# Folding the up biases of a mixture of experts into its weights: constant feature 127 instead of bias products

## The chip, the cores and the metric

The kernel runs on one core of one Trainium2 chip. The metric is the device time of one execution in microseconds, as the median of the runs. Times inside the program are counted from the start of the profiled execution's span.

## What is computed

One transformer layer on 4 x 512 tokens of 128 features: cross attention with 16 heads on 77 context rows, then a mixture of 8 experts, of which each token takes the best 2, and a shared expert that every token takes. Both parts work on a layer norm without scale and shift and are added to their input:

```python
x = x + xattn(layernorm(x), ctx, ...)
n = layernorm(x)
scores = softmax(n @ gate_w.T)            # 8 experts
idx = top_k(scores + gate_b, 2)           # weight of an expert: its score
def expert(n, w1, b1, w3, b3, w2, b2):    # 128 -> 176 -> 128
    h = silu((n @ w1 + b1) * (n @ w3 + b3))
    return h @ w2 + b2
x = x + sum_over_chosen(score * expert_e(n)) + shared_expert(n)
```

A layer norm without scale has features that sum to zero over the 128 of a token.

## The kernel before

The program is written out by hand for each engine, with semaphores between them. Every engine executes its own list in order, and so does SP's queue of transfers.

**Attention** (about 0 to 120 us). The 16 tiles of 128 tokens (4 batches of 4) run through a loop of slots i = 0 to 17. In slot i TensorE makes the scores of tile i (`logits`, line 959), VectorE takes the maxima and subtracts them (lines 605 to 613), ScalarE exponentiates (`exps`, line 456), TensorE transposes the probabilities (`turn_probs`, line 972), ScalarE moves them out of PSUM (`move_pt`, line 464), and TensorE multiplies with the values (`weigh`, line 991). Between these stand, batch by batch and one or two batches behind, the output projection, the second layer norm (`normalise2`, line 474, which writes the normalised rows to `xpa`), the router (`router`, line 1026, on TensorE, `router_softmax`, `choose`, `places` on VectorE, `break_ties` and `split_scores` on POOL) and the sending of rows to their expert's region in device memory (`send`, lines 360 and 362, indirect scatters on POOL). `second_copy` on POOL (line 331) makes the copy of the rows for the second chosen expert.

**Experts** (about 120 us to the end). The steps j = 0 to 27 each take two blocks of 128 rows: 8 shared steps read `xpa` directly and 20 pair steps load blocks from device memory. A step is `turn_block` (transposes, line 1068), `up` (lines 1091 and 1092), `turn_h` (line 1103) and `down` (lines 1116 and 1117) on TensorE, with moves and nonlinear parts on ScalarE (lines 499, 505, 511, 517) and VectorE (lines 773, 779, 787, and 796 or 802). TensorE's list for iteration j is turn_block(j+1), up(j), turn_h(j-1), down(j-2). The last batch's router stands between the first six steps. The results of a pair step are scattered by POOL (line 369), and at the end SP loads them and VectorE adds them.

**The up biases.** `up(j)` makes two products per block that accumulate: a bias product of 33 rows, `bias_rows` (ones in rows 0 and 32) with `b_st` (upper and lower parts of the biases in rows 0 and 32, so that the reduced format f32r loses nothing), and the product of the turned block with `w_up_sb`, 352 columns wide. `b_st` is prepared in slots 8, 10 and 12: SP loads a third of the biases to `stg`, ScalarE copies it in f32r (`upper_biases`, line 487), VectorE subtracts to get the lower part (`lower_biases`, line 768).

**The down weights.** In slot 6 ScalarE halves them in place (`small_weights`, lines 490 to 493); it waits for the three transfers of `w2_in`:

```python
act.wait_ge(w2_in, 48)
act.activation(w2a_sb[:, :], w2a_sb[:, :], ACT.Copy, scale=0.5).then_inc(w2_half, 1)
```

**SP's queue.** After the pieces of the value matrix SP issues, in this order, the router's weights, the three transfers of the down weights (w2a, w2b, b2), a fill of 528 KB inside device memory, the up weights and the biases (lines 250 to 257).

Of the kernel before, what the change touches and what calls it, by code (L numbers as in the profile page):

```python
# [8 lines left out]
E, HID = 8, 176  # L9
# [19 lines left out]
CH = 3 * UV  # L29
ROW = P + 4  # L30
# [23 lines left out]
C_EB = C_ON + P  # L54
# [13 lines left out]
def build(nc, x, ctx_t, w_q, w_kv, w_out, gate_wt, w_up, b_up, w2a, w2b, b2, vecs, consts, fill, out, xs, zs):  # L68
# [7 lines left out]
    with st:  # L76
# [14 lines left out]
        bias_rows = sb("bias_rows", P, f32r)  # L91
        stg = [sb(f"stg{i}", CH) for i in range(2)]
        w_up_sb = sb("w_up_sb", (E + 1) * UV)
        b_st = sb("b_st", (E + 1) * UV, f32r)
# [79 lines left out]
        stg_in = [sem(f"stg_in{i}") for i in range(2)]  # L174
        pads, w_his, b_los, w2_half = sem("pads"), sem("w_his"), sem("b_los"), sem("w2_half")
# [39 lines left out]
        N_STG = 3  # L215
        QUERY_SLOTS = [2, 5, 9]
        BIAS_SLOTS = [8, 10, 12]
# [4 lines left out]
        def _(sp):  # L222
# [16 lines left out]
            def stage(k):  # L239
                if k == 2:  # L240
                    sp.wait_ge(b_los, 1)
                sp.dma_start(stg[k % 2][0:33, :], b_up[:, k * CH:(k + 1) * CH]).then_inc(stg_in[k % 2], 16)

# [6 lines left out]
            sp.dma_start(gw_sb[:, :], gate_wt).then_inc(gw_in, 16)  # L250
            sp.dma_start(w2a_sb[:, :], w2a).then_inc(w2_in, 16)
# [3 lines left out]
            sp.dma_start(w_up_sb[:, :], w_up).then_inc(w_up_in, 16)  # L255
            for k in range(N_STG):
                stage(k)
# [31 lines left out]
        def _(pool):  # L289
# [37 lines left out]

            def second_copy(b):
                pool.wait_ge(xn2_ready, NT * (b + 1))
                tiles = slice(b * NT, (b + 1) * NT)  # L330
                pool.tensor_copy(xpb3[:, tiles, 0:P], xpa3[:, tiles, 0:P]).then_inc(xpb_ready, 1)
# [20 lines left out]
            def send(b, tiles):  # L352
                if tiles[0] == 0:
                    pool.wait_ge(pads, 9)
# [53 lines left out]
            keys(3)  # L408
            break_ties(0)
# [22 lines left out]
        def _(act):  # L432
# [52 lines left out]
            def upper_biases(k):  # L485
                act.wait_ge(stg_in[k % 2], 16 * (k // 2 + 1))
                act.activation(b_st[0:33, k * CH:(k + 1) * CH], stg[k % 2][0:33, :], ACT.Copy).then_inc(w_his, 1)

            def small_weights():
# [3 lines left out]
                act.activation(bias_rows[:, :], cst[:, C_ON:C_ON + P], ACT.Copy).then_inc(w2_half, 1)  # L493
# [32 lines left out]
            for i in range(NI + 2):  # L526
# [22 lines left out]
                if i in BIAS_SLOTS:  # L549
                    upper_biases(BIAS_SLOTS.index(i))  # L550
# [20 lines left out]
        def _(dve):  # L571
# [193 lines left out]
            def lower_biases(k):  # L765
                cols = slice(k * CH, (k + 1) * CH)
                dve.wait_ge(w_his, k + 1)
                dve.tensor_tensor(b_st[32:33, cols], stg[k % 2][32:33, :], b_st[32:33, cols].bitcast(f32),
                                  ALU.subtract).then_inc(b_los, 1)

# [10 lines left out]
            def gate(j):  # L781
# [3 lines left out]
                else:  # L785
                    dve.wait_ge(pads, 11)
# [43 lines left out]
            for i in range(NI + 2):  # L830
# [32 lines left out]
                if i in BIAS_SLOTS:  # L863
                    lower_biases(BIAS_SLOTS.index(i))
# [44 lines left out]
        def _(pe):  # L909
# [338 lines left out]
```

## Time and profile before

| | us |
|---|---|
| runs | 304.08, 299.59, 302.93 |
| median | 302.93 |
| profiled execution | 299.48 |
| its span | 297.7 |
| busy in the span: TensorE, VectorE, ScalarE, POOL | 238.2, 159.1, 111.6, 112.0 |

The span is the stretch between the first and the last instruction that the profile shows. Busy time of an engine says little by itself: a stage is set by the chain of work in it, which the profile follows back from the last instruction. All instants below are in this span.

### The profile page before, as it was taken

To read this page: it belongs to the slowest core of one execution; us is meant where nothing else is said; L and a number is where in the kernel's file an instruction comes from. 1 tells how busy PE (TensorE), PEld (TensorE's weight loads), DVE (VectorE), ACT (ScalarE), POOL (GpSimd) and SP (SyncE) were. 2 spreads that over 40 slices of the span, in tenths; PEclk is the share of its full clock that TensorE was granted. 3 is DMA by queue.
4 is the path that set the end of the run, shared out by engine and by line. 5 is a ranking of instruction groups with operands and counts; after the bars stand their busy time and mean duration, and the time that the engine had idled before them with its cause. 6 is when DMAs were issued, how large, how long until landed. Compare 5 with 4: busy or idle time off the path is not lost.

```text
span 297.7 us, 4383 instructions
## 1 busy us (share of the span) xinstructions
PE 238.2 (80%) x1391; PEld 170.7 (57%) x1391; DVE 159.1 (53%) x385; ACT 111.6 (38%) x221; POOL 112.0 (38%) x134
## 2 busy tenths in 40 slices
PE   2639989789677969898989329999999999999600
PEld 1427878678566958565655215665665656656400
DVE  4498897959796891464168302424424334334116
ACT  0418565964464444335021102433434424333000
POOL 2797340221037426711452700023353443534610
PEclk9999999999899797997586757999999999999655
DMA  7101017500001000100010332001221212201157
GB/s 201 60 4 15 6 8 222 221 18 3 0 0 49 27 3 27 45 2 0 24 49 10 104 78 77 9 11 54 63 63 47 71 49 62 72 19 37 35 177 264
DMA packets 18446, 17.02 MB, mean 57 GB/s; under 512 B 7764, under 2 KB 15572, under 8 KB 18280
## 3 DMA queue, kind: packets, MB, share of 16 engines
q1 hardware_dynamic: 15733, 11.94, 14.2%
q0 software_dynamic: 2304, 4.79, 4.9%
q8 instruction: 12, 0.20, 0.3%
q14 instruction: 10, 0.08, 0.1%
q10 hardware_dynamic: 387, 0.01, 0.1%
HBM read 10.74 MB, written 6.91 MB: 59 GB/s over the span
## 4 chain that ended last, share of the span: by engine, by line
PE 52%; DVE 21%; issue 8%; DMA 6%; ACT 6%; POOL 4%; SPq 1%; POOLq 0%; DVEq 0%
PE ps_lg L1092 14%; PE ps_m L1117 7%; PE ps_lg L1091 6%; DVE mx L609 6%; DVE lg L613 6%; PE ps_m L1116 5%; PE ps_m L991 5%; PE ps_t L1103 4%; PE ps_lg L1068 3%; DMA vw<-zs 2%; DVE lg L605 2%; PE ps_t L972 2%; ACT lg L456 2%; POOL zs L369 1%; POOL xs L360 1%
## 5 line engine op out<-in xcount | busy, mean ns | idle before, releaser
L369 POOL DMA_INDIRECT zs<-vw,x_all x40 | 38.4, 960 | 73.5 <-DVE vw L802 67.4
L773 DVE TENSOR_TENSOR lg<-ps_lg,lg 128x352 f32<-128x352 f32 x28 | 14.7, 524 | 78.6 <-ACT lg L505 78.6
L1092 PE MATMUL ps_lg<-w_up_sb,xbt 128*128 (+1 forms) x112 | 52.9, 556 | 0.0
L991 PE MATMUL ps_m<-vw,pt 128*128 128x99 f32 (+1 forms) x320 | 42.5, 293 | 4.9 <-DVE x_all L622 4.8
L991 PEld LDWEIGHTS ps_m<-vw,pt 128*128 128x128 f32 x320 | 41.3, 208 | 7.3 <-issue 5.2
L505 ACT ACTIVATE lg<-ps_lg 128x352 f32<-128x352 f32 x28 | 13.0, 464 | 59.8 <-PE ps_lg L1092 59.8
L456 ACT ACTIVATE lg<-lg 128x1232 f32<-128x1232 f32 x16 | 19.7, 1231 | 35.3 <-DVE lg L613 35.3
L972 PE MATMUL ps_t<-cst,lg 128*128 128x128 f32 x160 | 25.1, 292 | 8.1 <-ACT lg L456 4.4
L1117 PE MATMUL ps_m<-w2b_sb,pt 49*128 (+1 forms) x112 | 28.8, 339 | 0.0
L464 ACT ACTIVATE pt<-ps_t 128x512 f32<-128x512 f32 (+1 forms) x48 | 23.2, 516 | 9.6 <-PE ps_t L972 9.6
L1116 PE MATMUL ps_m<-w2a_sb,pt 128*128 (+1 forms) x112 | 26.3, 318 | 0.7 <-DVE vw L802 0.7
L972 PEld LDWEIGHTS ps_t<-cst,lg 128*128 128x128 f32 x160 | 18.9, 151 | 12.1 <-ACT lg L456 6.7
L1091 PE MATMUL ps_lg<-b_st,bias_rows 33*128 (+1 forms) x56 | 25.3, 453 | 0.3 <-ACT xbt L499 0.3
L1092 PEld LDWEIGHTS ps_lg<-w_up_sb,xbt 128*128 128x128 f32 x112 | 18.1, 203 | 10.5 <-issue 10.5
L499 ACT ACTIVATE xbt<-ps_lg 128x256 f32<-128x256 f32 x28 | 10.6, 383 | 35.5 <-PE ps_lg L1068 35.5
L360 POOL DMA_INDIRECT xs<-xpa,idx_a x16 | 15.8, 990 | 18.6 <-DVE xpa L733 14.4
L1091 PEld LDWEIGHTS ps_lg<-b_st,bias_rows 33*128 33x128 f32 x56 | 10.9, 196 | 20.6 <-issue 20.6
L291 POOL TENSOR_TENSOR rstd<-veps,mhalf 128x4 f32<-128x4 f32 x8 | 8.2, 1030 | 36.1 <-DVE veps L639 23.1
L1117 PEld LDWEIGHTS ps_m<-w2b_sb,pt 49*128 49x128 f32 x112 | 17.5, 196 | 7.3 <-issue 1.1
L1116 PEld LDWEIGHTS ps_m<-w2a_sb,pt 128*128 128x128 f32 x112 | 18.1, 203 | 4.6 <-issue 1.3
L1103 PEld LDWEIGHTS ps_t<-cst,h_sb 128*128 128x128 f32 x112 | 15.4, 154 | 8.4 <-issue 5.7
L1103 PE MATMUL ps_t<-cst,h_sb 128*128 128x128 f32 x112 | 18.6, 294 | 0.3 <-DVE h_sb L787 0.3
(154 smaller groups left out, 353.5 us busy)
## 6 DMA issues: line engine op xcount, KB each, us to landing
x_all<-xs SPq DMA_DIRECT2D x40, 66.0 KB, 1.9
vw<-zs SPq DMA_DIRECT2D x4, 512.0 KB, 5.8
w_up_sb<-w_up SPq DMA_DIRECT2D x1, 1584.0 KB, 10.3
out<-acc SPq DMA_DIRECT2D x4, 256.0 KB, 2.4
x_all<-x SPq DMA_DIRECT2D x1, 768.0 KB, 6.1
zs<-vw,x_all POOLq DMA_INDIRECT x40, 2.3
w2a_sb<-w2a SPq DMA_DIRECT2D x1, 576.0 KB
xs<-fill SPq DMA_DIRECT2D x1, 528.0 KB, 5.9
```

The lines of the kernel that those rows point to most:

```text
L360: pool.indirect_dma_start(xs, bass.IndirectOffsetOnAxis(ap=idx_a[:, i:i + 1].bitcast(u32), axis=0), xpa[:, i * ROW:(i + 1) * ROW], None).t ...
L369: pool.indirect_dma_start(zs, bass.IndirectOffsetOnAxis(ap=xblk[k][:, i * ROW + P:i * ROW + P + 1].bitcast(u32), axis=0), yo[k][:, i * D:( ...
L456: act.activation(lg[i % 2][:, 0:HZ], lg[i % 2][:, 0:HZ], ACT.Exp).then_inc(exp_done, 1)
L464: act.activation(pt[i % 2][:, g * BANK:g * BANK + cols], t_bank(k)[:, 0:cols], ACT.Copy).then_inc(pt_moved, 1)
L609: dve.tensor_reduce(m, src, AX, ALU.max).then_inc(mx_ready, 1)
L972: last = pe.transpose(tile_of(t_bank(k), c - 4 * g), tile_of(lg[i % 2], c), ident)
L991: last = pe.matmul(ps_m[:, o + w0:o + w1], tile_of(pt[i % 2], c), vw[:, v0 + w0:v0 + w1], start=(c == 0), stop=(c == NZC - 1))
L1091: pe.matmul(dst, bias_rows[0:33, :], b_st[0:33, cols], start=True, stop=False)
L1092: last = pe.matmul(dst, tile_of(xbt[j % 2], i), w_up_sb[:, cols], start=False, stop=True)
L1103: last = pe.transpose(tile_of(t_bank(n // 2), n % 2), tile_of(h_sb[j % 2], n), ident)
L1116: pe.matmul(dst, tile_of(ht[j % 2], 2 * i), w2a_sb[:, cols], start=True, stop=False)
L1117: last = pe.matmul(dst, tile_of(ht[j % 2], 2 * i + 1)[0:HB + 1, :], w2b_sb[0:HB + 1, cols], start=False, stop=True)
```

## The change

Feature 127 of each normalised row is no longer stored; the column holds the constant 1 (written once by POOL into `xpa` and `xpb`). Since the features sum to zero, feature 127 is minus the sum of the others, so row 127 of a weight matrix is subtracted from the rows 0 to 126 on the chip, and row 127 of the weights is then free for the biases. For the up weights the host sends `w_up` with the bias in row 127 and a second array `up_last` of the same size, 128 x 3168, with the old last row repeated (and zero in row 127); POOL subtracts the two in three pieces. The router's weights are treated in the same way, with zero in row 127. The bias products and all that prepared them (`bias_rows`, `b_st`, `stg`, lines 487, 493, 768) are gone. `normalise2` writes 127 columns, `second_copy` copies 127.

```diff
+            sp.dma_start(gw_last_sb[:, :], gate_last).then_inc(gw_in, 16)
+            sp.dma_start(w_up_sb[:, :], w_up).then_inc(w_up_in, 16)
+            sp.dma_start(up_last_sb[:, :], up_last).then_inc(w_up_in, 16)
             sp.dma_start(w2a_sb[:, :], w2a).then_inc(w2_in, 16)
             sp.dma_start(w2b_sb[0:HB, :], w2b).then_inc(w2_in, 16)
             sp.dma_start(w2b_sb[HB:HB + 1, :], b2).then_inc(w2_in, 16)
             sp.dma_start(xs[DEAD:DEAD + E * P, :], fill[E * P:2 * E * P, :]).then_inc(dead_in, 16)
-            sp.dma_start(w_up_sb[:, :], w_up).then_inc(w_up_in, 16)
-            for k in range(N_STG):
-                stage(k)
...
+            def fold_weights():
+                pool.wait_ge(gw_in, 32)
+                pool.tensor_tensor(gw_sb[:, :], gw_sb[:, :], gw_last_sb[:, :], ALU.subtract).then_inc(gw_folded, 1)
+                pool.wait_ge(w_up_in, 32)
+                for k in range(N_FOLD):
+                    cols = slice(k * CH, (k + 1) * CH)
+                    pool.tensor_tensor(w_up_sb[:, cols], w_up_sb[:, cols], up_last_sb[:, cols], ALU.subtract).then_inc(up_folded, 1)
...
-                pool.tensor_copy(xpb3[:, tiles, 0:P], xpa3[:, tiles, 0:P]).then_inc(xpb_ready, 1)
+                pool.tensor_copy(xpb3[:, tiles, 0:F1], xpa3[:, tiles, 0:F1]).then_inc(xpb_ready, 1)
...
+                pool.memset(a[:, :, F1:P], 1.0).then_inc(pads, 1)
...
             keys(3)
+            fold_weights()
             break_ties(0)
...
-                    act.activation(xpa[:, i * ROW:i * ROW + P], tile_of(acc, i), ACT.Identity,
+                    act.activation(xpa[:, i * ROW:i * ROW + F1], tile_of(acc, i)[:, 0:F1], ACT.Identity,
...
-                act.activation(bias_rows[:, :], cst[:, C_ON:C_ON + P], ACT.Copy).then_inc(w2_half, 1)
...
-                if i in BIAS_SLOTS:
-                    upper_biases(BIAS_SLOTS.index(i))
...
-                if i in BIAS_SLOTS:
-                    lower_biases(BIAS_SLOTS.index(i))
...
-                    pe.wait_ge(gw_in, 16)
+                    pe.wait_ge(gw_folded, 1)
...
-                    pe.wait_ge(w_up_in, 16)
-                    pe.wait_ge(b_los, N_STG)
-                    pe.wait_ge(w2_half, 3)
+                    pe.wait_ge(up_folded, N_FOLD)
+                    pe.wait_ge(w2_half, 2)
...
-                    pe.matmul(dst, bias_rows[0:33, :], b_st[0:33, cols], start=True, stop=False)
-                    last = pe.matmul(dst, tile_of(xbt[j % 2], i), w_up_sb[:, cols], start=False, stop=True)
+                    last = pe.matmul(dst, tile_of(xbt[j % 2], i), w_up_sb[:, cols], start=True, stop=True)
```

The first place where instructions move is SP's queue, from the router's weights to the wait for the tables. Before:

```order
L250 DMA gw_sb<-gate_wt 128x8
L251 DMA w2a_sb<-w2a 128x1152
L252 DMA w2b_sb<-w2b 48x1152
L253 DMA w2b_sb<-b 1x1152
L254 DMA xs<-fill 16x8448
L255 DMA w_up_sb<-w_up 128x3168
L242 DMA stg<-b_up 33x1056 x3
```

In the changed kernel (its own line numbers), the same place:

```order
L242 DMA gw_sb<-gate_wt 128x8
L243 DMA gw_last_sb<-gate_last 128x8
L244 DMA w_up_sb<-w_up 128x3168
L245 DMA up_last_sb<-up_last 128x3168
L246 DMA w2a_sb<-w2a 128x1152
L247 DMA w2b_sb<-w2b 48x1152
L248 DMA w2b_sb<-b 1x1152
L249 DMA xs<-fill 16x8448
```

The up weights and the new array of their size now stand ahead of the three transfers of the down weights, and the bias transfers are gone.

The second place is POOL's list around the last keys (`kb_hi`, `kb_lo`) and the first tie-breaking (`ceq`, `cgt`). Before:

```order
L331 COPY xpb<-xpa 128x4x128
L302 TENSOR_TENSOR kb_hi<-k_hi,cst 128x308
L302 TENSOR_TENSOR kb_lo<-k_lo,cst 128x308
L337 TENSOR_TENSOR ceq<-ceq,cst 128x256
L339 TENSOR_TENSOR cgt<-cgt,ceq 128x256
```

In the changed kernel:

```order
L331 COPY xpb<-xpa 128x4x127
L294 TENSOR_TENSOR kb_hi<-k_hi,cst 128x308
L294 TENSOR_TENSOR kb_lo<-k_lo,cst 128x308
L322 TENSOR_TENSOR gw_sb<-gw_sb,gw_last_sb 128x8
L326 TENSOR_TENSOR w_up_sb<-w_up_sb,up_last_sb 128x1056 x3
L337 TENSOR_TENSOR ceq<-ceq,cst 128x256
L339 TENSOR_TENSOR cgt<-cgt,ceq 128x256
```

The four subtractions of the fold have come between the last keys and the first tie-breaking; all else on POOL keeps its order.

## Rows read from the trace of the kernel before

**Rows 1.** The page: its head, and TensorE's granted clock in 40 slices, in tenths.
```profile
span 297.7 us, 4383 instructions
...
PEclk9999999999899797997586757999999999999655
```

**Rows 2.** The chain that ended last, shares of the span by engine, tile and line.
```profile
by line: PE ps_lg L1092 14.4%; issue 7.9%; PE ps_m L1117 7.0%; PE ps_lg L1091 6.3%; DVE mx L609 5.7%; DVE lg L613 5.5%; PE ps_m L1116 5.4%; PE ps_m L991 5.1%; PE ps_t L1103 3.9%; PE ps_lg L1068 3.0%; DMA vw<-zs 2.4%; DVE lg L605 1.9%; PE ps
```

**Rows 3.** Timeline of TensorE, pair stage: start us, duration us, engine, line, operation, count, [idle before].
```profile
176.65 0.66 PE L1068 MATMUL ps_lg<-cst,x_all 128*128 128x128 f32 x2 [10.21 <-DMA x_all<-xs]
...
183.58 0.44 PE L1068 MATMUL ps_lg<-cst,x_all 128*128 128x128 f32 x2
...
188.15 0.44 PE L1068 MATMUL ps_lg<-cst,x_all 128*128 128x128 f32 x2
188.52 0.42 PE L1091 MATMUL ps_lg<-b_st,bias_rows 33*128 x1
188.87 0.86 PE L1092 MATMUL ps_lg<-w_up_sb,xbt 128*128 x2
...
192.71 0.44 PE L1068 MATMUL ps_lg<-cst,x_all 128*128 128x128 f32 x2
```

**Rows 4.** Windows: us; busy (count) of TensorE, its weight loads, VectorE, ScalarE, POOL; clock, DMA, GB/s.
```profile
220.00:240.00 20.00, 20.00 (x88) 12.09 (x86) 7.59 (x18) 7.19 (x17) 8.41 (x9) 1.00 0.20 55
```

**Rows 5.** The chain between 118 and 182 us, shares of that window.
```profile
by line: PE ps_lg L1092 17.7%; issue 17.0%; PE ps_lg L1091 7.4%; POOL xs L360 6.0%; PE ps_m L1117 5.4%; POOL xs L362 5.0%; PE ps_t L1103 4.4%; DMA xs<-xpb,idx_b 4.2%; PE ps_m L1116 4.1%; PE ps_x L1026 4.0%; PE ps_m L991 3.6%; PE ps_lg L1068
```

**Rows 6.** Timeline of POOL: the first scatter of the last batch's rows.
```profile
161.62 0.96 POOL L360 DMA_INDIRECT xs<-xpa,idx_a  x1 [7.11 <-DVE xpa L733]
```

**Rows 7.** Groups by line: operation, shapes, count | busy us, mean ns | idle before.
```profile
L768 DVE TENSOR_TENSOR b_st<-stg,b_st 1x1056 fp32r<-1x1056 f32 x3 | 3.7, 1248 | 7.1 <-ACT b_st L487 7.1
```

**Rows 8.** Timeline of TensorE and VectorE around slots 8, 10 and 12.
```profile
63.19 0.31 PE L959 MATMUL ps_lg<-kb_hi,q_lo 32*128 32x308 f32 x4
...
65.92 1.43 DVE L609 TENSOR_REDUCE mx<-ps_lg 128x16 f32<-128x1232 f32 x1
...
75.81 0.17 DVE L693 CAST carry<-held 128x8 bf16<-128x8 f32 x1
...
78.81 0.26 DVE L620 RECIPROCAL rden<-ps_m 128x16 f32<-128x16 f32 x1
...
91.53 0.31 PE L959 MATMUL ps_lg<-kb_hi,q_lo 32*128 32x308 f32 x4
...
94.72 1.43 DVE L609 TENSOR_REDUCE mx<-ps_lg 128x16 f32<-128x1232 f32 x1
```

**Rows 9.** Timeline of SP's queue: issues of the weights.
```profile
46.25 0.42 SPq L251 DMA_DIRECT2D w2a_sb<-w2a  x1
...
47.19 0.28 SPq L253 DMA_DIRECT2D w2b_sb<-b  x1
...
48.23 0.58 SPq L255 DMA_DIRECT2D w_up_sb<-w_up  x1
```

**Rows 10.** Timeline of ScalarE: the halving of the down weights in slot 6.
```profile
51.59 1.16 ACT L491 ACTIVATE w2a_sb<-w2a_sb 128x1152 f32<-128x1152 f32 x1 [1.58 <-DMA w2b_sb<-b]
```

**Rows 11.** DMA issues: size, us from issue to landing.
```profile
w_up_sb<-w_up SPq DMA_DIRECT2D x1, 1584.0 KB, 10.3
...
w2a_sb<-w2a SPq DMA_DIRECT2D x1, 576.0 KB
```

**Rows 12.** Windows: one microsecond while the up weights moved.
```profile
53.00:54.00 1.00, 1.00 (x12) 1.00 (x11) 0.96 (x2) 1.00 (x3) 0.68 (x1) 1.00 0.99 418
```

**Rows 13.** Timeline of POOL and VectorE: subtractions, keys beside VectorE, first tie-breaking.
```profile
41.34 1.04 POOL L323 TENSOR_TENSOR x_all<-x_all,mv 128x512 f32<-128x512 f32 x1
...
59.25 1.88 DVE L613 TENSOR_TENSOR lg<-lg,mx 128x1232 f32<-128x1232 f32 x1
59.78 1.90 POOL L302 TENSOR_TENSOR kb_lo<-k_lo,cst 128x308 fp32r<-128x308 f32 x1
...
72.24 0.64 POOL L337 TENSOR_TENSOR ceq<-ceq,cst 128x256 f32<-128x256 f32 x1 [10.55 <-DVE cgt L678]
```

More of the change, by code:

```diff
@@ L29 @@
 CH = 3 * UV
+F1 = D - 1
 ROW = P + 4
@@ L53 @@
 C_ON = C_U + P
-C_EB = C_ON + P
+C_EB = C_ON
 C_J = C_EB + E
@@ L65, with build @@
 V_END = V_GB + E
-def build(nc, x, ctx_t, w_q, w_kv, w_out, gate_wt, w_up, b_up, w2a, w2b, b2, vecs, consts, fill, out, xs, zs):
+def build(nc, x, ctx_t, w_q, w_kv, w_out, gate_wt, gate_last, w_up, up_last, w2a, w2b, b2, vecs, consts, fill, out, xs, zs):
     f32, f32r, bf16 = mybir.dt.float32, mybir.dt.float32r, mybir.dt.bfloat16
@@ L90, in build @@
         upper_b, ones_b = sb("upper_b", P, bf16), sb("ones_b", P, bf16)
[L91 to L94, printed above, removed]
+        w_up_sb, up_last_sb = sb("w_up_sb", (E + 1) * UV), sb("up_last_sb", (E + 1) * UV)
+        gw_last_sb = sb("gw_last_sb", E)
         w2a_sb, w2b_sb = sb("w2a_sb", (E + 1) * D), sb("w2b_sb", (E + 1) * D)
@@ L173, in build @@
         gw_in, w2_in, dead_in, fill_in = sem("gw_in"), sem("w2_in"), sem("dead_in"), sem("fill_in")
-        stg_in = [sem(f"stg_in{i}") for i in range(2)]
-        pads, w_his, b_los, w2_half = sem("pads"), sem("w_his"), sem("b_los"), sem("w2_half")
+        pads, up_folded, gw_folded, w2_half = sem("pads"), sem("up_folded"), sem("gw_folded"), sem("w2_half")
         rank_consts = sem("rank_consts")
@@ L213, in build @@
         fin_a, fin_ready, out_done = sem("fin_a"), sem("fin_ready"), sem("out_done")
-        N_STG = 3
+        N_FOLD = 3
         QUERY_SLOTS = [2, 5, 9]
-        BIAS_SLOTS = [8, 10, 12]
         block = st.enter_context(nc.Block())
@@ L237, in place_values @@
                                  src[r0 - h * Z:r1 - h * Z, :, h * HD:(h + 1) * HD]).then_inc(done, 16)
[L239 to L242, printed above, removed]
             sp.wait_ge(v_moved, 1)
@@ L353, in send @@
                 if tiles[0] == 0:
-                    pool.wait_ge(pads, 9)
+                    pool.wait_ge(pads, 11)
                     pool.wait_ge(idx_ready, 2 * (b + 1))
@@ L483, in router_exp @@
                 act.activation(ge[:, :], ge[:, :], ACT.Exp).then_inc(gexp_ready, 1)
-            def upper_biases(k):
-                act.wait_ge(stg_in[k % 2], 16 * (k // 2 + 1))
-                act.activation(b_st[0:33, k * CH:(k + 1) * CH], stg[k % 2][0:33, :], ACT.Copy).then_inc(w_his, 1)
             def small_weights():
@@ L763, in tables @@
                                          ALU.mult, ALU.add).then_inc(tab_ready, 1)
[L765 to L769, printed above, removed]
             def p_step(j):
@@ L785, in gate @@
                 else:
-                    dve.wait_ge(pads, 11)
+                    dve.wait_ge(pads, 13)
                 dve.scalar_tensor_tensor(two(h_sb[j % 2][:, :])[:, :, 0:HID], two(t_sb[j % 2]), 1.0, two(p_sb[j % 2]),
@@ L1195 @@
     w_up = w_up.transpose(1, 0, 2).reshape(D, (E + 1) * UV)
+    up_last = np.broadcast_to(w_up[D - 1], (D, (E + 1) * UV)).copy()
+    up_last[D - 1] = 0
     b_row = np.concatenate([experts(a["L0_ffn_b1"], a["L0_ffn_sb1"]), experts(a["L0_ffn_b3"], a["L0_ffn_sb3"])], axis=1).reshape(-1)
-    b_up = np.zeros((33, (E + 1) * UV), f)
-    b_up[0] = b_row
-    b_up[32] = b_row
+    w_up[D - 1] = b_row
     w2 = experts(a["L0_ffn_w2"], a["L0_ffn_sw2"]).transpose(1, 0, 2).reshape(HID, (E + 1) * D)
@@ L1211 @@
     token = (np.arange(NI)[None, :] * P + np.arange(P)[:, None]).astype(np.int32)
-    ones_rows = np.zeros((P, P), f)
-    ones_rows[0] = 1
-    ones_rows[32] = 1
     consts = np.concatenate([
@@ L1221 @@
         np.triu(np.ones((P, P), f), 1),
-        ones_rows,
         everywhere(np.arange(E) * CAP),
@@ L1235 @@
         "x": x, "ctx_t": ctx_t, "w_q": a["L0_xattn_w_q"], "w_kv": a["L0_xattn_w_kv"], "w_out": a["L0_xattn_w_out"],
-        "gate_wt": a["L0_ffn_gate_w"].T, "w_up": w_up, "b_up": b_up, "w2a": w2[0:P], "w2b": w2[P:HID], "b2": b2,
+        "gate_wt": a["L0_ffn_gate_w"].T, "gate_last": np.broadcast_to(a["L0_ffn_gate_w"].T[D - 1], (P, E)),
+        "w_up": w_up, "up_last": up_last, "w2a": w2[0:P], "w2b": w2[P:HID], "b2": b2,
         "vecs": vecs, "consts": consts, "fill": fill,
```

## Prediction

> **What bounds the kernel now.** I read the page's activity slices first, then the chain that ended last, then the timeline of each stretch in which the chain passes through something the diff touches.
>
> The span is 297.7 us [rows 1]; the profiled execution took 299.48 us, so 1.8 us lie outside the span. TensorE's granted clock is at or near full speed (2.4 GHz) in most slices and at or near half (digits 5 and 6, 1.2 GHz) in some of the middle ones and at the end [rows 1]. In the chain of waits TensorE carries the most, and the bias products of line 1091 alone carry 6.3% of the span, 18.8 us [rows 2]. So they are not hidden work: the chain passes through them.
>
> In the pair stage (20 steps, from 176.65 us on) one step lasts 4.56 us from turning one block to turning the next (188.15 to 192.71), and in it TensorE goes from operation to operation without idle time: turn at 188.15, bias product at 188.52, expert product at 188.87 [rows 3]. The first step, after 10.21 us without work, took 6.93 us (176.65 to 183.58) [rows 3]: it ran at the lower clock. In 20 us of this stage TensorE was busy for 20.00, VectorE for 7.59, ScalarE for 7.19 and POOL for 8.41, at the full clock [rows 4]. Before that stage the chain goes through the shared expert's steps and the last router, which end in the last eight scatters of rows on POOL [rows 5, 6]; POOL sat idle 7.11 us before these, so they wait for what comes before.
>
> In the attention stage VectorE and the hand-offs between engines bound. There the old bias preparation stands in line in three slots: 3 VectorE subtractions of 1.25 us each, before which VectorE sat idle 7.1 us in all for ScalarE's copies [rows 7].
>
> **What the change takes away.** Each removed product costs what its place in the row of starts shows: 188.87 - 188.52 = 0.35 us [rows 3], two per step. In the pair stage that is 20 x 0.70 = 14.0 us. The first step has them at the lower clock, so it gives a little more; I take 14.2. Nothing else is late there at once: per step of 4.56 us the busiest other engine, POOL, works 4.56 x 8.41 / 20 = 1.9 us, VectorE 1.7 [rows 4], half of the new 3.86 us. Bounds: 7 us, if one of the two gaps stays because the weight load of the next product now shows; 15.3 us, the chain's 18.8 less the next term.
>
> In the window from 118 to 182 us the chain has 7.4% of 64 us, 4.7 us, in bias products [rows 5]. Two of them, at the lower clock, belong to the first pair step (1.2 us). That leaves 3.5 us for the shared stage. Bounds 2 to 5, since a part falls where the router's small VectorE work may be what is waited for.
>
> In the attention slots I ask what is late next once copy and subtraction are gone. Slot 8: VectorE's next maximum (65.92) needs scores that TensorE finished at 63.50 [rows 8]; with 0.3 us for the router's new wait below it starts at 63.85, 2.0 us earlier. Slot 10: the next reciprocal (78.81) could follow the end of the carry cast at 75.98, 2.8 us earlier. Slot 12: the maximum at 94.72 needs scores finished at 91.84, 2.8 us earlier [rows 8]. Sum 7.6 us. Floor: the 3.7 us of the subtractions; ceiling: these plus the idle time before them, 3.7 + 7.1 = 10.8 [rows 7].
>
> **What it adds or moves.** The largest added cost is one that the diff does not name: the order of the transfers on SP's queue. ScalarE's small_weights stands in slot 6 as before and waits for all three parts of the down weights. Before, these were issued at 46.25 to 47.19, ahead of the up weights (48.23) [rows 9], and ScalarE still waited 1.58 us for them, until 51.59 [rows 10]. Now 2 x 1584 KB stand in front of them. ScalarE executes in order: behind the waiting instruction stand the moves of the probabilities out of PSUM and the next exponential, TensorE's next transposes wait for these, and the whole attention loop stops. When does it go on? In front of its release lie 3168 + 576 + 221 = 3965 KB [rows 11], issued from 46.7 on. At the rate of the best stretch, 418 GB/s or 408 KB/us [rows 12], that takes 9.7 us, to 56.4. At the mean pace of the old queue (w2a issued at 46.25, w_up landed at 48.23 + 10.3 = 58.5; 2909 KB with the 528 KB fill in 12.3 us, 237 KB/us) it takes 16.7 us, to 63.4. I take the middle, 59.9: ScalarE waits 8.3 us longer. The dropped copy of the ones rows gives 0.2 back: +8.1 us. Bounds: +1.6 (the down weights are served beside the others, and only their later issue counts) to +11.8.
>
> TensorE will have idled for some 8 us then. After the 10.21 us of rows 3 the low clock cost 2.36 us in a step that was TensorE's alone; here VectorE's work is in line too, so I take 0.5 (0 to 2.4).
>
> The folding on POOL: one 128x8 and three 128x1056 subtractions. The trace has no such shape; the nearest is the 128x512 subtraction at 1.04 us [rows 13], so 1056 columns cost an estimated 2.15 us and the three 6.4 us. They stand behind the last keys (59.78 + 1.90 = 61.7, both times in the old frame) and in front of break_ties, for which POOL sat idle 10.55 us until 72.24 [rows 13]. The fold ends at 61.95 + 6.4 = 68.4, still before break_ties is due (70.2 after slot 8's gain). So POOL's idle time hides it: cost 0, except that the first router product waits for the small fold (0.3 us, counted above). Without that cover VectorE's choose would wait, and all attention behind it. Upper bound: the keys beside a VectorE operation took 1.90 us for 308 columns; at that pace a piece takes 6.5 us, the fold ends at 81.5 instead of the 70.2 at which break_ties is due; VectorE's maximum of 1.43 us in between hides a part, and choose comes 10 us late.
>
> The Trainium skill, SBUF — State Buffer, section "SBUF: two separate sides", says why such a pair slows: the shared pair of ports is an exclusive lock, and a VectorE instruction with two SBUF inputs and a GpSimd instruction exclude each other for a whole instruction. The trace agrees: line 613 with both inputs in SBUF took 1.88 us there, the keys 1.90 [rows 13]. By that rule no fold piece is slowed throughout; at most VectorE's four router operations with two SBUF inputs each wait for one piece, if the fold is still running then.
>
> The rest costs nothing I can see: 127 for 128 columns, two small memsets in POOL's slack, a smaller constant table, up weights that land long before the shared steps begin (after 118 us).
>
> **Sum.** 299.48 + 8.1 + 0.5 - 7.6 - 3.5 - 14.2 = 282.8 us on the profiled execution's footing, 5.6% less. That execution is close to the lowest of the runs (299.59); their median is 302.93, 1.2% above it, which would make 286. I predict 284 for the median.
>
> **Rivals.**
> *Transfers side by side.* If the down weights do not queue behind the up weights, the wait grows by 1.6 instead of 8.3 us: 277. For it: they landed before, while a fill and the up weights were already moving. Against: one queue issues them all.
> *The fold is late.* VectorE waits for break_ties, +10 us: 292 on the profiled footing. For it: the 1.90 us keys. Against: VectorE's long operations read PSUM in that stretch.
> *The clock.* With fewer products TensorE idles more between the shared steps and keeps the low clock longer. The step of 6.93 us shows 2.4 us per such stretch; two more make 288. Against: the pair stage has no idle time.
> *A gap stays in each pair step.* The next weight load shows: 7 us less gain, 290. Against: TensorE's other products follow one another without such gaps.
> *Slower.* The place is ScalarE's wait in slot 6. Its price grows one to one with the landing, and the whole gain is gone if the weights land at 59.9 + 16.7 = 76.6, which is 3965 KB in 29.9 us, 133 KB/us; at 100 KB/us it is 86.4 and 309 us. Against: even the tail-laden mean was 237.
>
> **How the numbers follow.** Chances: forecast 0.52, side by side 0.14, fold late 0.12, clock 0.10, gap stays 0.08, slower 0.04. The range 276 to 293 takes in the first rivals and both footings, with the 309 left out. A measurement can tell about 2% from no change here, so faster by that is below 296.9: nearly all of the cases but the slower one and the end of the fold's, 0.92; within 2% 0.05; slower 0.03.
>
> **What would show it.** Pair steps of 3.86 us, without line 1091; ScalarE's wait before the scaling of w2a near 10 us, released by the down weights' transfer; TensorE idle meanwhile and at 1.2 GHz behind it; three POOL subtractions near 2.15 us that end before break_ties' inputs; no VectorE wait of 3.0, 1.6 and 2.5 us in slots 8, 10, 12. I am wrong if the pair step stays above 4.2 us, if ScalarE's wait stays under 4 us, or if VectorE's rank sum (choose) waits for POOL.

## The result, and the profile after

Four runs of the changed kernel took 270.25, 267.82, 268.67 and 270.58 us, median 269.46; four of the kernel before, beside them, had a median of 303.50. The ratio is 0.891 (95% interval 0.881 to 0.902); here and below a ratio leaves out runs that took over 1.5% longer than the fastest of the same kernel. The prediction was 284 us with a range of 276 to 293: the direction was right, and the time lies below the range. The profiled execution took 270.25 us, its span is 268.4.

The page's clock slices (against [rows 1]), and its chain by line (against [rows 2]):

```profile
PEclk9999999995999799959979865599999999999655
...
SPq L233 13%; PE ps_lg L1077 12%; PE ps_m L1102 8%; PE ps_m L1101 6%; PE ps_m L978 5%; PE ps_t L1088 4%; DMA w2b_sb<-b 4%; PE ps_lg L1055 3%; DVE lg L608 3%; DVE mx L604 3%; DMA vw<-zs 2%; PE ps_t L959 2%; DMA vec<-vecs 2%; ACT xpa L476 2%; PE ps_x L899 1%
```

The bias products are out of the chain, and something new is in it: a transfer, of the last part of the down weights (`w2b_sb<-b`), behind the issues that stand ahead of it in SP's queue (`SPq L233` are those of the value matrix's pieces). That is the wait on ScalarE that the prediction named. The tenth slice (60 to 67 us) shows the half clock behind it.

**The pair stage.** TensorE's timeline, columns as in [rows 3]: the first pair step, and a step at the full clock.

```profile
171.77 0.66 PE L1055 MATMUL ps_lg<-cst,x_all 128*128 128x128 f32 x2 [11.88 <-DMA x_all<-xs]
...
177.16 0.44 PE L1055 MATMUL ps_lg<-cst,x_all 128*128 128x128 f32 x2
...
184.09 0.44 PE L1055 MATMUL ps_lg<-cst,x_all 128*128 128x128 f32 x2
184.36 1.35 PE L1077 MATMUL ps_lg<-w_up_sb,xbt 128*128 x4
185.55 0.60 PE L1088 MATMUL ps_t<-cst,h_sb 128*128 128x128 f32 x4
...
187.55 0.44 PE L1055 MATMUL ps_lg<-cst,x_all 128*128 128x128 f32 x2
```

The step lasts 187.55 - 184.09 = 3.46 us where 3.86 was forecast and 4.56 was before. Read the expert products by their starts. Before, the first took 189.66 - 188.87 = 0.79 us, bias product excluded [rows 3, and the load of 189.66 below], the second 190.71 - 190.01 = 0.70:

```profile
190.01 0.86 PE L1092 MATMUL ps_lg<-w_up_sb,xbt 128*128 x2
190.71 0.60 PE L1103 MATMUL ps_t<-cst,h_sb 128*128 128x128 f32 x4
```

Now four matrix instructions, two products, take 185.55 - 184.36 = 1.19 us, 0.59 a product. So not only the bias products went: what stands behind them became shorter too. Their weight loads point to why. TensorE's weight loads (the engine PEld) before, in the step of [rows 3]:

```profile
188.51 0.18 PEld L1091 LDWEIGHTS ps_lg<-b_st,bias_rows 33*128 33x128 f32 x1 [0.17 <-issue]
188.87 0.30 PEld L1092 LDWEIGHTS ps_lg<-w_up_sb,xbt 128*128 128x128 f32 x2 [0.17 <-issue]
189.66 0.18 PEld L1091 LDWEIGHTS ps_lg<-b_st,bias_rows 33*128 33x128 f32 x1 [0.49 <-issue]
```

and after:

```profile
184.25 0.89 PEld L1077 LDWEIGHTS ps_lg<-w_up_sb,xbt 128*128 128x128 f32 x4
```

Before, each load starts at the instant at which its own product starts (188.87 and 188.87), after a stretch of no loading: the load is not hidden behind the product ahead of it. After, the load starts at 184.25, 0.11 us before its product. The kernel before showed this in rows that the prediction did not look at.

In the 20 us from 200 to 220 TensorE is still the one that is always busy (20.00); VectorE, ScalarE and POOL are busy for 10.30, 9.80 and 10.89 us, 29 to 36% more than in [rows 4].

**ScalarE's wait.** SP's queue and ScalarE, against [rows 9, 10], and TensorE behind it:

```profile
47.45 0.43 SPq L244 DMA_DIRECT2D w_up_sb<-w_up  x1
...
48.40 0.43 SPq L246 DMA_DIRECT2D w2a_sb<-w2a  x1
```
```profile
60.54 1.16 ACT L489 ACTIVATE w2a_sb<-w2a_sb 128x1152 f32<-128x1152 f32 x1 [9.79 <-DMA w2b_sb<-b]
```
```profile
63.29 0.69 PE L959 MATMUL ps_t<-cst,lg 128*128 128x128 f32 x2 [8.19 <-ACT pt L466]
```

The wait is 9.79 us against 1.58, 8.2 us longer, and it ends at 60.54 (forecast: 59.9, 8.3 us longer). TensorE idles 8.19 us, and it comes back at the lower level, 1.2 GHz: the windows (columns as in [rows 4]) show a granted clock of 0.50 where it worked again, and 1.00 from 67 us.

```profile
63.00:66.00 3.00, 2.71 (x19) 2.07 (x20) 0.90 (x1) 3.00 (x7) 0.00 (x0) 0.50 0.03 8
67.00:70.00 3.00, 3.00 (x30) 3.00 (x28) 2.96 (x3) 1.11 (x4) 3.00 (x5) 1.00 0.00 0
```

**The fold.** POOL's timeline, against [rows 13]:

```profile
68.59 1.40 POOL L322 TENSOR_TENSOR gw_sb<-gw_sb,gw_last_sb 128x8 f32<-128x8 f32 x1
69.96 7.22 POOL L326 TENSOR_TENSOR w_up_sb<-w_up_sb,up_last_sb 128x1056 f32<-128x1056 f32 x3
78.43 0.64 POOL L337 TENSOR_TENSOR ceq<-ceq,cst 128x256 f32<-128x256 f32 x1 [1.25 <-DVE cgt L673]
```

The three pieces take 2.4 us each (forecast 2.15), end at 77.2, and break_ties then still waits 1.25 us for VectorE: the fold is over before its result could hold anything up.

### The profile page after: what moved, and what is told of

Its sections match the earlier page's. It is cut to its first block, busy times and chain, and to the rows that moved or that the text cites. A ratio compares the mean times of both kernels' runs of the same rounds, so it can differ in the third digit from the quotient of the medians.

```text
span 268.4 us, 4228 instructions
## 1 busy us (share of the span) xinstructions
PE 202.6 (75%) x1335; PEld 160.2 (60%) x1335; DVE 155.1 (58%) x382; ACT 109.3 (41%) x217; POOL 119.4 (44%) x140
## 4 chain that ended last, share of the span: by engine, by line
PE 45%; SPq 15%; DVE 11%; DMA 10%; issue 8%; ACT 5%; POOL 5%; POOLq 0%; DVEq 0%; ACTq 0%
SPq L233 13%; PE ps_lg L1077 12%; PE ps_m L1102 8%; PE ps_m L1101 6%; PE ps_m L978 5%; PE ps_t L1088 4%; DMA w2b_sb<-b 4%; PE ps_lg L1055 3%; DVE lg L608 3%; DVE mx L604 3%; DMA vw<-zs 2%; PE ps_t L959 2%; DMA vec<-vecs 2%; ACT xpa L476 2%; PE ps_x L899 1%
## 5 line engine op out<-in xcount | busy, mean ns | idle before, releaser
L978 PE MATMUL ps_m<-vw,pt 128*128 128x99 f32 (+1 forms) x320 | 41.7, 289 | 0.1
L1077 PE MATMUL ps_lg<-w_up_sb,xbt 128*128 (+1 forms) x112 | 40.8, 490 | 0.3 <-ACT xbt L496 0.3
L959 PE MATMUL ps_t<-cst,lg 128*128 128x128 f32 x160 | 25.9, 298 | 15.6 <-ACT pt L466 8.2
L959 PEld LDWEIGHTS ps_t<-cst,lg 128*128 128x128 f32 x160 | 19.5, 154 | 19.6 <-ACT pt L466 8.6
L1102 PE MATMUL ps_m<-w2b_sb,pt 49*128 (+1 forms) x112 | 28.2, 333 | 0.0
L1077 PEld LDWEIGHTS ps_lg<-w_up_sb,xbt 128*128 128x128 f32 x112 | 20.2, 201 | 7.2 <-issue 1.6
L604 DVE TENSOR_REDUCE mx<-ps_lg 128x16 f32<-128x1232 f32 x12 | 17.2, 1436 | 3.0 <-PE ps_lg L946 3.0
L776 DVE SCALAR_TENSOR_TENSOR h_sb<-lg 128x352 f32<-128x352 f32 x28 | 14.7, 525 | 7.0 <-ACT lg L514 7.0
```

What stands on the lines that cost most here:

```text
L604: dve.tensor_reduce(m, src, AX, ALU.max).then_inc(mx_ready, 1)
L959: last = pe.transpose(tile_of(t_bank(k), c - 4 * g), tile_of(lg[i % 2], c), ident)
L978: last = pe.matmul(ps_m[:, o + w0:o + w1], tile_of(pt[i % 2], c), vw[:, v0 + w0:v0 + w1], start=(c == 0), stop=(c == NZC - 1))
L1077: last = pe.matmul(dst, tile_of(xbt[j % 2], i), w_up_sb[:, cols], start=True, stop=True)
L1102: last = pe.matmul(dst, tile_of(ht[j % 2], 2 * i + 1)[0:HB + 1, :], w2b_sb[0:HB + 1, cols], start=False, stop=True)
```

## The experiments

### Why the expert product was longer behind a bias product

Three theories were open: the change of format between the two products (f32r to f32), the change in the number of rows (33 to 128), and accumulating onto a bank that was just written. Three kernels, all made from the kernel before.

**Bias products of both blocks first.** For each step bias, bias, expert, expert instead of bias, expert, bias, expert.

```diff
                 for i, e in enumerate(picked[j]):
+                    pe.matmul(uv_banks(j, 0, UV)[:, i, :], bias_rows[0:33, :], b_st[0:33, bass.ds(e * UV, UV)], start=True, stop=False)
+                for i, e in enumerate(picked[j]):
...
-                    pe.matmul(dst, bias_rows[0:33, :], b_st[0:33, cols], start=True, stop=False)
```

> The kernel before, with the bias products of both blocks of a step issued ahead of both expert products instead of bias, expert, bias, expert. Theory A and B (a price at each passage from a bias product to an expert product): one such passage per step instead of two, pair step about 4.56 - 0.15 = 4.4 us, first expert product of a step 0.75 us, the second 0.60. Theory C (accumulating onto a bank that was written just before): other work now lies between the two, both expert products about 0.60, pair step about 4.25 us. If each expert product is simply slower when it accumulates: 4.56 us, unchanged.

TensorE's timeline of one step at the full clock:

```profile
189.03 0.44 PE L1068 MATMUL ps_lg<-cst,x_all 128*128 128x128 f32 x2
189.40 0.59 PE L1089 MATMUL ps_lg<-b_st,bias_rows 33*128 x2
189.91 1.45 PE L1093 MATMUL ps_lg<-w_up_sb,xbt 128*128 x4
...
193.20 0.44 PE L1068 MATMUL ps_lg<-cst,x_all 128*128 128x128 f32 x2
```

The step is 4.17 us, 0.39 less than 4.56, with the same instructions in another order; the two runs took 283.32 and 288.51 us. The gain is larger than every forecast, because these counted only the passage from a bias product to an expert product. The order also saves a passage back, from 128 rows to 33: two passages go, 0.19 us each.

**Bias product over 128 rows.** The same product with 95 rows of zeros more.

The transfers and ScalarE's copies of the biases carry 128 rows too (not shown).

```diff
-                    pe.matmul(dst, bias_rows[0:33, :], b_st[0:33, cols], start=True, stop=False)
+                    pe.matmul(dst, bias_rows[:, :], b_st[:, cols], start=True, stop=False)
...
```

> The kernel before, with the bias product over 128 rows instead of 33 (the other rows hold zeros on both sides), still f32r; its transfers and copies carry 128 rows too. Theory A (format): nothing changes in the pair stage, expert product 0.70 to 0.79 us per block, pair step 4.56 us. Theory B (rows): the expert product falls to 0.60 and the pair step to about 4.2 us. Theory C (accumulating): 4.56 us.

TensorE's timeline, and the expert product's weight load:

```profile
188.06 0.44 PE L1068 MATMUL ps_lg<-cst,x_all 128*128 128x128 f32 x2
188.26 0.41 PE L1091 MATMUL ps_lg<-b_st,bias_rows 128*128 x1
188.50 0.75 PE L1092 MATMUL ps_lg<-w_up_sb,xbt 128*128 x2
...
191.85 0.44 PE L1068 MATMUL ps_lg<-cst,x_all 128*128 128x128 f32 x2
```
```profile
188.34 0.35 PEld L1092 LDWEIGHTS ps_lg<-w_up_sb,xbt 128*128 128x128 f32 x2
```

The step is 3.79 us, and the expert product's weights load at 188.34, 0.16 us ahead of the product at 188.50, while the bias product runs. Format and accumulation are as before; only the rows changed. The median is 280.56 us (278.97 and 282.14), ratio 0.940 (0.902 to 0.977). So a kernel that keeps every bias product and makes them four times as tall is about 18 us faster than the kernel before (by the ratio; the profiled spans, 297.7 and 280.3, differ by 17.4).

Four, two and no passages between 33 and 128 rows give 4.56, 4.17 and 3.79 us: (4.56 - 3.79) / 4 = 0.19 us each. The changed kernel's step without the two products is 3.46: they cost (3.79 - 3.46) / 2 = 0.165 us each by themselves. So of the 1.10 us that a step loses, 0.77 are passages and 0.33 are products. What TensorE does at a passage is shown only in that the weight load starts with its product; whether the load alone is held back, or the product ahead has to finish first, no run here separates.

**Bias product in f32.** `bias_rows` and `b_st` in f32 instead of f32r, 33 rows as before; run twice.

> The kernel before, with the bias product's two operands (the ones rows and the bias parts) stored and multiplied in f32 instead of f32r; nothing else changes. It asks why the expert product of 352 columns lasted 0.79 and 0.70 us per block behind a bias product and lasts 0.59 us alone. Theory A (the change of format between the two products costs the time): the expert product falls to about 0.60 us per block, the bias product rises to about 0.6, a pair step lasts 4.56 + 2 x (0.25 - 0.15) = about 4.8 us. Theory B (the weight load of 128 rows does not hide behind a product of 33 rows): the expert product stays at 0.70 to 0.79, a pair step lasts 4.56 + 2 x 0.25 = about 5.1 us. Theory C (accumulating onto a bank that was just written costs the time): as theory B, expert product 0.70 to 0.79.

> The kernel with the bias product in f32 once more, for its pair steps at the full clock. Theory of the passages (rows, not format): each of the four up products of a step lasts 0.70 to 0.79 us, the pair step 5.4 us, the time near 321 us. Theory of the format: expert products of 0.60 us, pair step under 4.9 us.

The times are 321.12 and 359.09 us, then 327.60 and 341.28; in the profiled executions the clock was at 1.2 GHz in a part of the pair stage (0.50 in 200 to 220 us of the second), so only a step at the full clock is read, of the second:

```profile
301.58 0.44 PE L1068 MATMUL ps_lg<-cst,x_all 128*128 128x128 f32 x2
301.95 0.86 PE L1091 MATMUL ps_lg<-b_st,bias_rows 33*128 x2
302.73 0.86 PE L1092 MATMUL ps_lg<-w_up_sb,xbt 128*128 x2
303.52 0.86 PE L1091 MATMUL ps_lg<-b_st,bias_rows 33*128 x2
...
307.00 0.44 PE L1068 MATMUL ps_lg<-cst,x_all 128*128 128x128 f32 x2
```

With one format throughout, the expert product still takes 0.79 us (303.52 - 302.73): the format is not the cause. The bias product takes 0.78 us (302.73 - 301.95), as long as the expert product with four times its rows, so the rows themselves cost nothing; only their change does. The step of 5.42 us lies above both forecasts of the first run (4.8 and 5.1), because the bias product grew by 0.43 us where 0.25 was assumed; the 5.4 of the second forecast was set after the first run. The weight loads of the two:

```profile
301.94 0.29 PEld L1091 LDWEIGHTS ps_lg<-b_st,bias_rows 33*128 33x128 f32 x2 [0.17 <-issue]
302.73 0.30 PEld L1092 LDWEIGHTS ps_lg<-w_up_sb,xbt 128*128 128x128 f32 x2 [0.49 <-issue]
```

The Trainium skill, TensorE: Matmul & The Clock Gate, section "Step-by-step: what each phase is for", says of a weight load that its time does not depend on the row count, and that it is pulled ahead when the row groups do not conflict or the spare weight buffer is its target. The trace agrees with the first (0.29 us for two loads of 33 rows, 0.30 for two of 128); on the second the runs say when it did not happen here: next to a product of 33 rows.

### What the two removals are worth alone

**Bias products out, preparation kept** (from the kernel before).

```diff
-                    pe.matmul(dst, bias_rows[0:33, :], b_st[0:33, cols], start=True, stop=False)
-                    last = pe.matmul(dst, tile_of(xbt[j % 2], i), w_up_sb[:, cols], start=False, stop=True)
+                    last = pe.matmul(dst, tile_of(xbt[j % 2], i), w_up_sb[:, cols], start=True, stop=True)
```

> The kernel before without the bias products of the up projections, their preparation kept; the output lacks the up biases. Theory: with them go four passages of 0.19 us and two products of 0.165 us per step, 1.10 us: pair step 3.46 us, about 22.5 us in the pair stage and 8 in the shared stage, time 272 us (269 to 275) with the attention stage as before. Rival (only what the two products showed in the row of starts, 0.70 us per step): pair step 3.86 us, time 285.

Median 271.44 us (270.99 and 271.89), ratio 0.897 (0.888 to 0.905), pair step 3.46 us:

```profile
187.61 0.44 PE L1068 MATMUL ps_lg<-cst,x_all 128*128 128x128 f32 x2
...
191.08 0.44 PE L1068 MATMUL ps_lg<-cst,x_all 128*128 128x128 f32 x2
```

The median beside it is 302.84, 31.4 us more; the profiled spans (297.7 and 269.2) differ by 28.5. 28 steps x 1.10 would make 30.8. In the trace attention ends as before (its last `weigh` starts at 118.67, before at 118.63), the first pair step starts at 169.58 instead of 176.65: 7.1 of the 28.5 us are in the shared stage, 21.4 behind it.

**Preparation out too.** As above, without the stage transfers, the three copies and the three subtractions.

```diff
-        BIAS_SLOTS = [8, 10, 12]
+        BIAS_SLOTS = []
...
-            for k in range(N_STG):
-                stage(k)
...
```

> As the run without bias products, and without their preparation too (no transfers of the biases, no copies on ScalarE, no subtractions on VectorE); the output lacks the up biases. It is the removal alone, with nothing added. Theory: the three slots give 7 us (6 to 8) below the run that keeps the preparation, 265 us, and the changed kernel with the down weights first, 260.7, is no slower than this, since its additions are hidden. Rival: the preparation was beside the bound and the time stays within 2 us of the run that keeps it.

Median 260.46 us (261.98 and 258.94): 11.0 less than with the preparation, more than the 6 to 8 expected; two runs each, so by their spread this difference is good to about 2 us. The traces give 8.4 us at the end of attention (110.24 against 118.67) and 9.0 in the span (260.2 against 269.2). In the slots it is what was forecast. VectorE's maxima around slot 12, with the preparation:

```profile
87.52 1.44 DVE L609 TENSOR_REDUCE mx<-lg 128x16 f32<-128x1232 f32 x1
92.97 1.25 DVE L768 TENSOR_TENSOR b_st<-stg,b_st 1x1056 fp32r<-1x1056 f32 x1 [2.54 <-ACT b_st L487]
...
94.75 1.43 DVE L609 TENSOR_REDUCE mx<-ps_lg 128x16 f32<-128x1232 f32 x1
```

and without:

```profile
82.62 1.44 DVE L606 TENSOR_REDUCE mx<-lg 128x16 f32<-128x1232 f32 x1
...
87.02 1.44 DVE L606 TENSOR_REDUCE mx<-ps_lg 128x16 f32<-128x1232 f32 x1 [1.00 <-PE ps_lg L956]
```

From maximum to maximum 7.23 us became 4.40: 2.8, as forecast for this slot. Slots 8 and 10 gave 2.4 and 2.9 (forecast 2.0 and 2.8).

### What the additions cost

**Down weights first** (from the changed kernel).

```diff
-            sp.dma_start(w_up_sb[:, :], w_up).then_inc(w_up_in, 16)
-            sp.dma_start(up_last_sb[:, :], up_last).then_inc(w_up_in, 16)
             sp.dma_start(w2a_sb[:, :], w2a).then_inc(w2_in, 16)
             sp.dma_start(w2b_sb[0:HB, :], w2b).then_inc(w2_in, 16)
             sp.dma_start(w2b_sb[HB:HB + 1, :], b2).then_inc(w2_in, 16)
+            sp.dma_start(w_up_sb[:, :], w_up).then_inc(w_up_in, 16)
+            sp.dma_start(up_last_sb[:, :], up_last).then_inc(w_up_in, 16)
```

> The changed kernel, with the three transfers of the down weights issued ahead of the two of the up weights on SP's queue, as they were in the kernel before; nothing else changes. Theory: ScalarE's wait of 9.79 us in slot 6 is the transfers' order alone. Then the wait falls to 1.5 to 3 us, all that follows comes about 7.5 us earlier, the half-clock stretch behind the wait goes, and the time is 262 us (259 to 264) against 269.5. Rival: the loss in the attention stage sits elsewhere (the first 0.75 us of it is there before any weight moves), or the later up weights make the fold late: the wait falls but the time stays above 266 us.

Median 260.66 us (259.11 to 262.43, four runs), ratio 0.871 (0.851 to 0.892). ScalarE's wait is 1.03 us:

```profile
52.25 1.16 ACT L489 ACTIVATE w2a_sb<-w2a_sb 128x1152 f32<-128x1152 f32 x1 [1.03 <-DMA w2b_sb<-b]
```

Two lines of the program, moved, were worth 269.46 - 260.66 = 8.8 us by the medians and 268.4 - 260.6 = 7.8 by the profiled spans. Nothing else that was added costs anything that shows: the kernel with no up biases at all took 260.46, the same within the spread of its two runs.

**No fold**, once on the changed kernel and once on the one with the down weights first.

```diff
-                pool.wait_ge(w_up_in, 32)
-                for k in range(N_FOLD):
-                    cols = slice(k * CH, (k + 1) * CH)
-                    pool.tensor_tensor(w_up_sb[:, cols], w_up_sb[:, cols], up_last_sb[:, cols], ALU.subtract).then_inc(up_folded, 1)
...
```

> The changed kernel without the three subtractions from the up weights on POOL (their transfers stay), so the up products use unfolded weights and the output is not the layer's. Theory: the fold lies in POOL's idle time, and the time stays at 269.5 us within 1.5. Rival: VectorE's choices and the sends of rows come after it, and up to 3 x 2.43 = 7.3 us go: 262.

> The run with the down weights first, without the three subtractions from the up weights on POOL (the up products use unfolded weights, so the output is not the layer's). Theory: the fold is hidden by POOL's idle time, and the time stays at 260.7 us within 1.5. Rival: it holds up the router's choices or the sends by part of its 7.2 us: 257 or less.

Medians 268.46 us (267.47 and 269.46; with the fold 269.46) and 262.51 us (260.29 to 263.35; with the fold 260.66). Taking 7.2 us of work away from POOL changes the median by -1.0 and by +1.9 us, which is how far medians of two to four runs differ here, and both forecasts of 262 and 257 failed: the fold is hidden to within that.

### Is the same price paid elsewhere?

`down` alternates products of 128 and of 49 rows. If the passages cost there too, zeros can buy them out.

**Down over 128 rows**, from the version with the down weights first; a transfer of zeros fills the rest of `w2b_sb`. The turned rows beside them hold zeros in both versions.

```diff
+            sp.dma_start(w2b_sb[HB + 1:P, :], w2pad).then_inc(pad_in, 16)
...
-                    last = pe.matmul(dst, tile_of(ht[j % 2], 2 * i + 1)[0:HB + 1, :], w2b_sb[0:HB + 1, cols], start=False, stop=True)
+                    last = pe.matmul(dst, tile_of(ht[j % 2], 2 * i + 1), w2b_sb[:, cols], start=False, stop=True)
...
```

> The kernel of the run before with the down weights first, and the second product of down over 128 rows instead of 49: the rows added to the weights are zeros, sent by one more transfer of 364 KB behind the up weights. Theory of the passages: TensorE cannot load the next weights ahead where a product of 128 rows meets one of fewer rows, in either direction. The up products gave 0.19 us per passage (pair steps of 4.56, 4.17 and 3.79 us with four, two and no passages); the four passages of down go too, the pair step falls from 3.46 us to 2.7 to 3.0 us, the weight loads of down start ahead of their products, and the time is 249 us (244 to 253) against 260.7. Rival: in down the products are of 128 columns only, the weight loads of 0.15 us are the bound with or without passages: the step stays above 3.3 us and the time within 2 us of 260.7.

Median 255.31 us (254.70 to 256.50), ratio 0.845 (0.838 to 0.851): between the two theories, slower than the 244 to 253 of the one and faster than the 260.7 of the other. The timeline shows both halves; first two products of down with 49 rows, in the version with the down weights first:

```profile
186.07 0.49 PE L1101 MATMUL ps_m<-w2a_sb,pt 128*128 x2
186.49 0.49 PE L1102 MATMUL ps_m<-w2b_sb,pt 49*128 x2
```

and with 128 rows:

```profile
186.67 0.39 PE L1104 MATMUL ps_m<-w2a_sb,pt 128*128 x2
186.89 0.39 PE L1105 MATMUL ps_m<-w2b_sb,pt 128*128 x2
...
187.56 0.38 PE L1057 MATMUL ps_lg<-cst,x_all 128*128 128x128 f32 x2
188.31 1.45 PE L1080 MATMUL ps_lg<-w_up_sb,xbt 128*128 x4 [0.37 <-issue]
...
190.92 0.39 PE L1057 MATMUL ps_lg<-cst,x_all 128*128 128x128 f32 x2
```

The products of down now follow each other in 0.22 us instead of 0.42, as the theory of passages says. But the step is 3.36 us: a gap of 0.37 us has opened before `up` that no other engine ends. Between `turn_block` and `up` TensorE's own list loads the two expert numbers into registers.

**Expert numbers early.** The loads for step j + 1 moved to behind `up(j)`.

```diff
                 if j < NSTEP:
                     up(j)
+                if j + 1 < NSTEP and SEQ[j][0] == "pair" and SEQ[j + 1][0] == "pair":
+                    pick(j + 1)
...
```

> The run with down over 128 rows, with TensorE's loads of the two expert numbers of step j + 1 moved from between turn_block and up to right behind up(j). In that run the down products lost 0.2 us each and yet the pair step fell only from 3.46 to 3.36 us, since a gap of 0.36 us stands before up in each step, for which the trace names no other engine. Theory: the gap is TensorE's own sequencer loading the two numbers, hidden as long as the products before it are slow. Then the gap goes, the pair step falls to about 3.0 us and the time to 249 us (247 to 252). Rival: up waits there for ScalarE's move of the turned block (one of the gaps ends with it): the step stays at 3.36 us and the time at 255.3 within 1.5.

Median 248.17 us (245.82 to 251.09, four runs), ratio 0.826 (0.818 to 0.834). The gap is gone, and a step in which nothing is waited for takes 2.77 us:

```profile
187.62 0.39 PE L1057 MATMUL ps_lg<-cst,x_all 128*128 128x128 f32 x2
187.84 1.38 PE L1084 MATMUL ps_lg<-w_up_sb,xbt 128*128 x4
...
190.39 0.38 PE L1057 MATMUL ps_lg<-cst,x_all 128*128 128x128 f32 x2
...
197.62 0.41 PE L1057 MATMUL ps_lg<-cst,x_all 128*128 128x128 f32 x2 [1.54 <-DMA x_all<-xs]
```

That is 0.59 us less than 3.36, more than the gap of 0.37. From `turn_block` to `up` 0.75 us (188.31 - 187.56) became 0.22 (187.84 - 187.62): without the register loads between them, the weights of `up` load 0.07 us ahead of their product again (187.77; in the run before they started with it, at 188.30). But three times TensorE now waits 0.5 to 1.5 us for the transfer of the next blocks, as the last line shows, and the mean of the 17 steps from 166.68 to 218.00 us is 3.02 us, the forecast's 3.0. This is the fastest version found: 21 us below the changed kernel. POOL is close behind TensorE in it, with two scatters per step 1.26 us apart (210.34 and 211.60).

**112 rows instead of 128**, to see whether the row counts must be equal.

```diff
-                    last = pe.matmul(dst, tile_of(ht[j % 2], 2 * i + 1), w2b_sb[:, cols], start=False, stop=True)
+                    last = pe.matmul(dst, tile_of(ht[j % 2], 2 * i + 1)[0:112, :], w2b_sb[0:112, cols], start=False, stop=True)
```

> The run with the expert numbers loaded early, with the second product of down over 112 rows instead of 128 (rows 49 to 111 are zeros as before). It asks what must be equal at a passage. If the number of rows itself: the weight loads of down start with their products again, four passages of about 0.2 us return, pair step about 3.4 us and time about 260. If only that both reach into the last part of the array's rows: pair step 2.77 us as with 128 rows, time 248.

Median 249.06 us (248.40 and 249.71), as with 128 rows, and the products follow each other in 0.23 us, the weights of the second loading from 191.61, 0.11 us ahead of it:

```profile
191.49 0.39 PE L1108 MATMUL ps_m<-w2a_sb,pt 128*128 x2
191.72 0.39 PE L1109 MATMUL ps_m<-w2b_sb,pt 112*128 x2
```

So the counts need not be equal: 112 beside 128 is free, 49 and 33 beside 128 are not. Where between 49 and 112 the price begins was not tried.

## Why the prediction missed its range

**The step that failed** is the first term: "Each removed product costs what its place in the row of starts shows: 188.87 - 188.52 = 0.35 us". A place in the row of starts says what an instruction takes, not what it takes from its neighbours. The two products took 0.70 us of starts per step. What went with them was 1.10: the expert products behind them took 0.79 and 0.70 us and need 0.59, and the turn ahead of them 0.37 (188.52 - 188.15 [rows 3]) and needs 0.27. The mechanism, removal of work from a stage that TensorE bounds, was right; the size was 0.70 for 1.10. In the pair stage to the end of the span, 14.2 were forecast and 24.4 came (297.7 - 176.65 = 121.05 became 268.4 - 171.77 = 96.63); 19 x 1.10 plus the first step's 6.93 - 5.39 = 1.54 make 22.4 of them. The other 2.0 lie behind the last turn of a block (265.73 and 239.50 us), and what gave them stays open. None of the prediction's three signs of being wrong came: none was set for a pair step below 3.86 us.

**The shared stage** is the second mis-sized term, 3.5 us for 7.1 (the run without the bias products alone) to 8.1 (118.63 to 176.65 before, 121.81 to 171.77 after). It was taken from the chain's share in lines of bias products [rows 5], which misses the lengthened neighbours in the same way; that these are the whole of the rest was not tried.

**Right by mechanism and size:** ScalarE's wait, 8.2 us longer where 8.3 were forecast, and with the clock behind it 8.8 us by experiment (7.8 by the spans) for 8.1 + 0.5. That the size fits to 0.1 us is in part luck: 59.9 was the middle between two paces that gave 56.4 and 63.4, and no row showed which would hold. The fold at nothing: no price by two runs. The place of the down weights' transfers was the only real price of the change, and it was read from the order of SP's queue and one line of waits.

**The attention slots** were forecast at 7.6 us. The removal alone gave 8.4 in the trace, slot by slot near the forecast. In the changed kernel's own profile slot 12 gave less: its two maxima are 5.96 us apart (90.75 and 96.71) against 4.40, and the granted clock was 0.77 in 92 to 96 us. Four of the five profiles with the fold show such a dip there, with maxima 5.24 to 5.96 us apart; the fastest version, which has the fold as well, has none, and neither have the three without the fold and without the bias preparation (4.40 and 4.41). So the fold may have a part in it; what sets it off stays open, and the times without the fold show no gain.

**The sum again with measured terms:** 302.84 (the kernel before, beside the two removals) - 31.4 (products) - 11.0 (preparation) + 8.8 (order of transfers) + 0 (fold) = 269.2 us, against 269.46. The terms are differences along one row of kernels and cancel, so the agreement says one thing only: the kernel without up biases (260.46) and the changed kernel with the down weights first (260.66) take the same time.

**The rivals.** "Transfers side by side" fell: the down weights did queue behind the up weights (the two arrays landed at 54.2 and 57.9 us and the wait ended at 60.54). "Slower" would have needed a landing at 76.6. "The fold is late", "the clock" and "a gap stays in each pair step" did not happen. The last had the right object, the weight load next to a bias product, and the wrong sign: it asked whether a load would come into view once the products were gone, where the loads were in view already and went out of it. The bound of 15.3 us for the pair stage came from the same chain lines and so was no upper bound. The footing of the sum (284 against 282.8) made the miss slightly larger.

## What to carry to other kernels

Before pricing the removal of a small product, look at the weight loads around it. A load that starts together with its own product was not hidden, and the neighbour is paying; here that was 70% of what the products cost, and padding with zeros to 128 rows would have bought it without the rest of the change. When a weight changes its place in a queue of transfers, look for the engine that waits for what now stands behind it: two lines moved back gave some 8 us. When TensorE gets faster, its own register loads are the next to show, and then the transfers of its blocks.

## What the hardware showed that was not expected

Between a product of 128 rows and one of 33, in either direction, TensorE did not load weights ahead, at 0.19 us per passage; between 128 and 49 rows at about 0.2 us (0.42 against 0.22 from start to start; (3.46 - 2.77) / 4 = 0.17 by the step). Between 128 and 112 rows it did (191.61 for a product at 191.72). The number of rows itself cost nothing: 0.78 us for 33 rows, 0.79 for 128, each with one passage ahead of it.

POOL's subtraction of two 128x8 operands took 1.40 us in the changed kernel and 0.20 in the one with the down weights first. In the first it stood beside VectorE's line 608, with both inputs in SBUF (68.05 to 69.94 us), and ended as that did, which fits the exclusion that the prediction weighed for the keys.

Two register loads on TensorE's list cost 0.59 us per undisturbed step (3.36 against 2.77) once the products before them were short: 0.37 as a gap, most of the rest because the weight load behind them no longer started ahead. While those products were long (step of 3.46 us) no gap showed.
